# ScalarE takes the LN passes of a transformer block, and VectorE's program is put in another order

## The chip, the cores and the metric

One Trainium2 chip, one core. The time is that of one execution on the device in microseconds (us), median of several. Engines: TensorE (PE) multiplies, VectorE (DVE) and ScalarE (ACT) work on SBUF and PSUM, GpSimd (POOL) on SBUF, SyncE (SP) issues DMAs. Each runs its own program in order and waits on semaphores.

## The reference

A block with pre-LN attention and a routed FFN over x of 8 batches, 512 tokens, 128 channels:

```python
x = x + attn(layernorm(x))
x = x + ffn(layernorm(x))
# attn: 16 heads; q and one set of keys from low-rank latents (RMS-normed), rope;
#   a1 = causal softmax over keys k1 (latent), a3 = causal over kw, both 512x512 a head
#   scores = x @ w_imp; idx = sorted top_k(scores, 32); a2 = softmax over those 32 tokens
#   out = (g0*a1 + g1*a2 + g2*a3) @ w_proj, g = softmax(mean over tokens of x @ w_gate)
# ffn: probs = softmax(xt @ Wr + br) over 64 experts; each expert's column is sorted over
#   all 4096 tokens, summed in groups of 64, the best groups kept; fs = kept probs, normed
#   out = sum over experts of (silu(up) * gate * fs) @ Wdown + fs @ bdown
def _layernorm(x, axis=-1, eps=1e-5):
    m, v = mean(x), var(x)
    return (x - m) / jnp.sqrt(v + eps)
```

## The kernel before

Everything in the attention stage is float32. It runs over 8 batches and, in each, over 4 groups of 4 heads (`g` 0 to 3). A group is six units (`UNIT_QT`, `UNIT_ARMS`): a unit is 128 queries of 4 heads against the keys up to them, of both causal arms (units 0 and 1), or of one. In a unit:

- PE multiplies the scores of the 4 heads into PSUM banks 0 to 3 (L1150; in unit 0 also the 32 picked tokens, L1140), as soon as the exponentials of the unit before have read these banks.
- VectorE takes the row maxima (`row_max`, L1638), ScalarE exponentials with their sums (`exponentials`, L770), VectorE the reciprocals of the sums for one pair of heads (`one_over`, L1644), and GpSimd multiplies the probabilities by them (`normalise`, L601), two instructions for each pair.
- PE transposes the probabilities ("turns", L1165) into banks 4, 5 and 7, VectorE or ScalarE copies them out (`turned_out`, L1650, L760), PE multiplies them by the values (L1184), one unit later.

The banks 4, 5 and 7 are given out in turn: a tile needs the read of the tile three places before it (`UNIT_TILES`). In group 3 the tile `key` comes three places ahead of the second turn of unit 3, in group 2 `gl` does; `runs` and `t2` in group 1 are three ahead of the first two turns of group 2.

Between these stand the side tasks of the neighbouring batches, in an order written out by hand for each engine. VectorE's are: rope products (`q_turned` L1588, `k_turned` L1595, `shared_out`), whose two halves GpSimd adds (`sum_q` L607, `sum_k` L612, `sum_shared` L617); the LN of the batch before for the router (`norm_x2`, in group 0) and of the next batch (`norm_next`, in group 1), both by `norm` with the root by integer steps and three Newton rounds (`rsqrt`, L1472 to L1477, on 128x4 numbers); the gate logits (`gate_logits`, group 2) and roots of the latents (`roots`, group 2); the ranks of the 32 picked tokens (`top_round`, `ranks`, `one_hot`, `selT_out`, group 3); and the sorting of the router's probabilities of one batch, 45 passes of two instructions each (`sort(n)`: L2113 maxima, L2114 minima, tiles `parts`, from pass 36 on `runs`). `LATE = 27` is the pass at which a batch's sorting goes over to the next batch's groups 0 and 1. `Chain` is a helper that makes an instruction wait for the one before it.

The first batch has no sorting. After the eight batches comes the routed FFN (from about 1858 us), which the change does not touch.

## Time and profile before

| | |
|---|---|
| median of 3 runs | 2309.2 us (2307.37 to 2310.85) |
| profiled execution | 2304.72 us |
| its span, first to last instruction | 2302.9 us |
| granted TensorE clock, mean | 0.937 |
| VectorE, ScalarE, GpSimd busy | 1860.8, 1104.9, 1095.6 us |

Busy is the time an engine was executing. The granted clock is the share of full speed that TensorE was given; it has two levels here, 0.5 (1.2 GHz) and 1.0 (2.4 GHz). A wait of an engine counts only if it is on the path to the end.

### The profile page before, as it was taken

Reading aid. Unit: us, or ns where it says so; the run is one execution under the profiler, and the core shown is the slowest. Engines: PE = TensorE matmul, PEld = TensorE weight load, DVE = VectorE, ACT = ScalarE, POOL = GpSimd, SP = SyncE. Lnnn points to the kernel's source line nnn. Section 1 sums busy time; section 2 is a strip of 40 time slices with the busy share of each in tenths; the row PEclk is TensorE's granted clock in tenths of the full one; section 3 lists DMA queues with packets and bytes.
Section 4 is the critical chain, followed back from the end, with each engine's and each line's share of the span. In section 5 each row is a group of like instructions: output and inputs, shape, how many; then the busy total and the mean of one; then the engine's idle time right before and its main releaser. Section 6 shows DMA issues by size and latency. Waiting matters only on the chain.

```text
span 2302.9 us, 53991 instructions
## 1 busy us (share of the span) xinstructions
PE 2078.2 (90%) x21584; PEld 1393.4 (61%) x21584; DVE 1860.8 (81%) x3773; ACT 1104.9 (48%) x3087; POOL 1095.6 (48%) x1031
## 2 busy tenths in 40 slices
PE   4899999989998999899989998999899879995899
PEld 2566666656665666566656666666666544442898
DVE  5467699878987898789878987998798869998565
ACT  1445555545554554455445554555455458874000
POOL 1354555444544554445445544554455447785000
PEclk9899999889988998899889988998899989999899
DMA  4000000000000000000000000000000233432775
GB/s 119 2 2 2 2 7 6 2 2 6 6 2 2 6 6 2 2 6 6 2 2 6 7 1 2 6 6 2 1 6 6 88 96 155 161 159 84 236 228 166
DMA packets 34040, 92.61 MB, mean 40 GB/s; under 512 B 4544, under 2 KB 10432, under 8 KB 33536
## 3 DMA queue, kind: packets, MB, share of 16 engines
q1 hardware_dynamic: 20352, 53.50, 7.4%
q10 hardware_dynamic: 13440, 35.66, 3.9%
q8 instruction: 174, 2.85, 0.5%
q14 instruction: 74, 0.61, 0.1%
HBM read 47.86 MB, written 39.71 MB: 38 GB/s over the span
## 4 chain that ended last, share of the span: by engine, by line
PE 59%; DVE 30%; ACT 4%; issue 3%; POOL 1%; SPq 0%; DMA 0%; POOLq 0%; ACTq 0%; DVEq 0%
PE banks L1150 12%; PE banks L1165 9%; DVE nmax L1638 6%; PE banks L1184 5%; PE banks L1453 4%; PE banks L1140 4%; PE banks L1374 4%; PE banks L1378 3%; PE banks L1059 3%; DVE turnAB L1595 3%; ACT prob L770 2%; DVE parts L2113 2%; DVE pT L1650 2%; PE banks L1065 2%; DVE runs L2114 2%
## 5 line engine op out<-in xcount | busy, mean ns | idle before, releaser
L601 POOL TENSOR_TENSOR prob<-prob,rec 128x512 f32<-128x512 f32 (+2 forms) x768 | 695.8, 929 | 885.6 <-DVE rec L1644 885.5
L770 ACT ACTIVATE prob<-banks,nmax 128x128 f32<-128x128 f32 (+3 forms) x1024 | 529.0, 540 | 253.6 <-DVE nmax L1638 236.7
L1638 DVE TENSOR_REDUCE nmax<-banks 128x1 f32<-128x384 f32 (+6 forms) x576 | 402.2, 738 | 148.9 <-PE banks L1150 147.7
L1165 PE MATMUL banks<-cst,prob 128*128 128x128 f32 x2560 | 412.9, 293 | 102.6 <-POOL prob L601 29.4
L760 ACT ACTIVATE pT<-banks 128x512 f32<-128x512 f32 (+1 forms) x413 | 227.1, 560 | 576.5 <-PE banks L1165 575.5
L1165 PEld LDWEIGHTS banks<-cst,prob 128*128 128x128 f32 x2560 | 296.4, 147 | 324.8 <-issue 209.3
L1150 PE MATMUL banks<-kC,qC 32*128 32x384 f32 (+3 forms) x3072 | 278.3, 499 | 0.0
L1650 DVE COPY pT<-banks 128x512 f32<-128x512 f32 (+1 forms) x287 | 182.3, 635 | 63.6 <-PE banks L1165 63.0
L770 ACT ACTIVATION_READ_ACCUMULATOR prob<-banks,nmax 128x1 f32 x1024 | 224.6, 219 | 0.0
L1150 PEld LDWEIGHTS banks<-kC,qC 32*128 32x128 f32 x3072 | 157.4, 218 | 70.4 <-issue 48.7
L1184 PE MATMUL banks<-pT,v 128*32 128x128 f32 x5120 | 189.2, 286 | 7.1 <-DVE pT L1650 4.8
L1184 PEld LDWEIGHTS banks<-pT,v 128*32 128x32 f32 x5120 | 133.8, 113 | 79.7 <-issue 67.5
L1150 PE MATMUL banks<-shared,qC 32*128 32x128 f32 (+3 forms) x2048 | 178.4, 464 | 0.0
L2113 DVE TENSOR_TENSOR parts<-parts 128x128 f32<-128x128 f32 x297 | 157.6, 531 | 10.1 <-ACT parts L802 4.5
L2114 DVE TENSOR_TENSOR parts<-parts 128x128 f32<-128x128 f32 x297 | 158.6, 534 | 0.0
L1150 PEld LDWEIGHTS banks<-shared,qC 32*128 32x128 f32 x2048 | 90.6, 194 | 35.9 <-issue 21.1
L1059 PE MATMUL banks<-ql,wide 96*128 96x512 f32 x192 | 102.7, 617 | 5.0 <-DVE shared L1579 3.1
L1065 PE MATMUL banks<-xnTT,wide 128*128 128x512 f32 x192 | 100.3, 604 | 6.3 <-DVEq L183 6.3
L1644 DVE RECIPROCAL rec<-den 128x2 f32<-128x2 f32 (+1 forms) x384 | 59.7, 160 | 45.6 <-ACT prob L770 43.5
L1140 PEld LDWEIGHTS banks<-ksC,qC 32*128 32x128 f32 x3072 | 91.5, 192 | 6.9 <-issue 6.9
L1140 PE MATMUL banks<-ksC,qC 32*128 32x32 f32 x3072 | 95.2, 277 | 0.0
L1150 PE MATMUL banks<-k0N,qC 32*128 32x128 f32 (+3 forms) x1024 | 94.9, 441 | 0.0
(271 smaller groups left out, 3452.8 us busy)
## 6 DMA issues: line engine op xcount, KB each, us to landing
hidden_dram<-v ACTq DMA_DIRECT2D x32, 512.0 KB, 2.6
prob<-hidden_dram SPq DMA_DIRECT2D x22, 512.0 KB, 3.9
hidden_dram<-qC ACTq DMA_DIRECT2D x16, 512.0 KB, 2.6
hidden_dram<-kC ACTq DMA_DIRECT2D x16, 512.0 KB, 2.6
qC<-hidden_dram SPq DMA_DIRECT2D x11, 512.0 KB, 4.4
kC<-hidden_dram SPq DMA_DIRECT2D x11, 512.0 KB, 3.8
k0N<-hidden_dram SPq DMA_DIRECT2D x10, 512.0 KB, 4.4
v<-hidden_dram SPq DMA_DIRECT2D x10, 512.0 KB, 4.3
```

What stands on the lines that cost most here:

```text
L601: pool.tensor_tensor(p, p, rec[:, n % 2, h, 0:arms].unsqueeze(2).to_broadcast([P, arms, reach(n)]), ALU.mult).then_inc(normed[h].sem, 1)
L760: reads.done(b, g, name, act.activation(turned_to(n, k), turned_from(g, n, k), ACT.Copy))
L770: ins = act.activation(prob[:, n % 2, h, cols], banks[:, h, cols], ACT.Exp, bias=nmax[:, n % 2, h, a:a + 1], accum_out=den[:, n % 2, h, a: ...
L1059: pe.matmul(dst, wq[:, (g + 1) % NG, COMP[name]], ql[0:QL], start=True, stop=True).then_inc(pe_q.sem, 1)
L1140: pe.matmul(bank(h)[:, a:a + KEEP], qC[rows(h), par, c, tile(t)], ksC[rows(h), c], start=False, stop=True, skip_group_check=True, tile_pos ...
L1150: mm = pe.matmul(bank(h)[:, i * W_:(i + 1) * W_], qC[rows(h), par, c, tile(qt)], keys, start=False, stop=True, skip_group_check=True, tile ...
L1165: mm = pe.transpose(dst[:, tile(i * blocks(n) + j)], prob[:, n % 2, h, tile(j)], ident)
L1184: mm = pe.matmul(bank(6)[h * VD:(h + 1) * VD, tile(qt)], v13[:, par, arm, kb, h], pT[:, n % 2, h, a], start=(n == 0 and i == 0 and kb == 0 ...
L1638: dve.tensor_reduce(nmax[:, n % 2, at, 0:len(UNIT_ARMS[n])], scores_of(n, at), AX.X, ALU.max, negate=True)\
L1650: reads.done(b, g, f"t{n}{k}", dve.tensor_copy(turned_to(n, k), turned_from(g, n, k)))
L2113: dve.tensor_tensor(o[:, :, 0:d], lo, hi, ALU.max)
L2114: return dve.tensor_tensor(o[:, :, d:2 * d], lo, hi, ALU.min)
```

## The change

In the middle batches (1 to 6) VectorE no longer makes a normalised copy for the LN. It sums the rows (`norm_shared`, k = 0) and gives the negative mean; ScalarE takes the squares of row plus mean with their sums (`norm_squares`, behind the exponentials of unit 4); VectorE makes scale and shift from them (k = 1 and 2); ScalarE writes row times scale plus shift (`norm_scale`, behind the exponentials of unit 5). The first and last batches keep `norm`.

VectorE's order changes in every group: `one_over` stands as early in each unit as its exponentials allow, the sorting passes behind it; `gate_logits` and `one_hot` stand at the end of unit 3 instead of behind the row maxima of unit 4. GpSimd multiplies both pairs of units 3 and 4 before it does `normalise_picked`, `sum_shared`, `sum_k` and `latents`. The passes in groups 0 to 3 go from 10, 8, 12, 15 to 13, 10, 12, 10, and `LATE` becomes 22. PE's and SyncE's programs stay as they are.

```diff
--- before.py
+++ after.py
...
-LATE = 27
+LATE = 22
...
+    def skip(self, count):
+        self.n += count
+        self.eng.sem_inc(self.flag.sem, count)
...
+            def norm_squares(b, which):
+
+                act.wait_ge(mean_ready.sem, mean_ready.at(b - 1, which + 1))
+                if which:
+                    act.wait_ge(pe_x2T.sem, pe_x2T.at(b - 1, 1))
+                else:
+                    act.wait_ge(pe_selT.sem, pe_selT.at(b, 1))
+                rows_ = xres[:, (b + 2 * which - 1) * TT:(b + 2 * which) * TT, :]
+                for t in range(TT):
+                    ins = act.activation(xn[:, t], rows_[:, t], ACT.Square, bias=st[:, t:t + 1],
+                                         accum_out=st[:, 4 + t:5 + t])
+                ins.then_inc(var_ready.sem, 1)
+
+            def norm_scale(b, which):
+                act.wait_ge(scale_ready.sem, scale_ready.at(b - 1, which + 1))
+                rows_ = xres[:, (b + 2 * which - 1) * TT:(b + 2 * which) * TT, :]
+                for t in range(TT):
+                    ins = act.activation(xn[:, t], rows_[:, t], ACT.Identity, bias=st[:, 56 + t:57 + t],
+                                         scale=st[:, 8 + t:9 + t])
+                ins.then_inc(xn_ready.sem if which else x2_ready.sem, 1)
```

```diff
+                if g == 0 and not first and not last:
+                    norm_squares(b, 0)
+                if g == 1 and not first and not last:
+                    norm_squares(b, 1)
...
+                if g == 0 and not first and not last:
+                    norm_scale(b, 0)
+                if g == 1 and not first and not last:
+                    norm_scale(b, 1)
...
+            def norm_shared(step, rows, k, b, which):
+
+
+
+                mean, var, y, tmp = st[:, 0:4], st[:, 4:8], st[:, 8:12], st[:, 12:16]
+                if k == 0:
+                    step(dve.tensor_reduce(tmp, rows, AX.X, ALU.add))
+                    dve.tensor_scalar(mean, tmp, -1.0 / C, None, ALU.mult)\
+                        .then_inc(mean_ready.sem, 1)
+                if k == 1:
+                    dve.wait_ge(var_ready.sem, var_ready.at(b - 1, which + 1))
+                    step(dve.tensor_scalar(var, var, 1.0 / C, EPS_LN, ALU.mult, ALU.add))
+                    rsqrt(step, var, y, tmp, (0,))
+                if k == 2:
+                    rsqrt(step, var, y, tmp, (1,))
+                    step.skip(5)
+                    dve.tensor_tensor(st[:, 56:60], mean, y, ALU.mult).then_inc(scale_ready.sem, 1)
```

```diff
                 normalise(it, 3, 0)
+                normalise(it, 3, 1)
                 normalise_picked(it)
                 if g == 3 and sides:
                     sum_shared(b)
-                normalise(it, 3, 1)
 
                 normalise(it, 4, 0)
+                normalise(it, 4, 1)
                 if sides:
                     sum_k(b, g)
                 if g == 2 and kind != "last":
                     latents(b)
-                normalise(it, 4, 1)
 
                 normalise(it, 5, 0)
```

```diff
                     reads.without(b, g, "qX1")
-                sort(1)
+                one_over(it, 0, 0)
                 if start:
                     reads.without(b, g, "t53")
                 else:
                     turned_out(b, g, 5, 3)
-                one_over(it, 0, 0)
-                sort(0 if g == 3 and sides else 1)
                 one_over(it, 0, 1)
+                sort(1)
                 if sides:
                     q_turned(b, g, 1)
                 else:
                     reads.without(b, g, "qX2")
                 if g == 3 and sides:
                     top_round(chains["p"], b)
-                sort(0 if g == 3 and sides else 1)
+                sort(0 if g == 3 and sides else 2)
 
                 row_max(it, 1, 0)
                 row_max(it, 1, 1)
                 row_max(it, 1, 2, 3)
                 one_over(it, 1, 0)
                 turned_out(b, g, 0, 0)
+                one_over(it, 1, 1)
                 if g == 3 and sides:
                     top_round(chains["p"], b)
-                sort({0: 3, 1: 3, 2: 4 if last else 3, 3: 2 if sides else 4}[g])
+                sort({0: 2, 1: 2, 2: 2, 3: 1 if sides else 2}[g])
                 turned_out(b, g, 0, 1)
-                one_over(it, 1, 1)
+                sort({0: 1, 1: 1, 2: 2 if last else 1, 3: 1 if sides else 2}[g])
...
-                if g == 0 and not first:
-                    dve.wait_ge(*read_by(b, 0, "proj"))
-                    norm_x2(0, 1)
-                if g == 1 and not last:
-                    if not first:
-                        dve.wait_ge(pe_x2T.sem, pe_x2T.at(b - 1, 1))
-                    norm_next(0, 1)
-                if g == 2 and not last:
-                    squares(chains["p"], b, not first)
-                sort({0: 1, 1: 1, 2: 4 if last else 2, 3: 4}[g])
-
-                row_max(it, 4, 0)
-                row_max(it, 4, 1)
-                row_max(it, 4, 2, 3)
                 if g == 2 and last:
                     reads.without(b, g, "gl")
                 elif g == 2:
@@ -1836,29 +1881,40 @@
                     one_hot(b)
                 elif g == 3:
                     reads.without(b, g, "key")
+                if g == 0 and not first:
+                    dve.wait_ge(*read_by(b, 0, "proj"))
+                    norm_x2(0)
+                if g == 1 and not last:
+                    if not first:
+                        dve.wait_ge(pe_x2T.sem, pe_x2T.at(b - 1, 1))
+                    norm_next(0)
+                if g == 2 and not last:
+                    squares(chains["p"], b, not first)
+                sort({0: 2, 1: 1, 2: 4 if last else 0, 3: 1 if sides else 4}[g])
+
+                row_max(it, 4, 0)
+                row_max(it, 4, 1)
+                row_max(it, 4, 2, 3)
                 turned_out(b, g, 3, 1)
                 one_over(it, 4, 0)
-                if g == 0 and not first:
-                    norm_x2(2)
-                if g == 1 and not first:
-                    router_probs(chains["t"], b - 1)
-                    chains["t"].close()
                 if g == 2 and not last:
                     roots(chains["p"], (0,))
-                sort({0: 0, 1: 0, 2: 2 if last else 0, 3: 1 if sides else 2}[g])
-                turned_out(b, g, 3, 3)
-                if g == 1 and not last:
-                    if not first:
-                        dve.wait_ge(probs_ready.sem, probs_ready.at(b - 1, 1))
-                    norm_next(2)
+                one_over(it, 4, 1)
                 if g == 2 and not last:
                     roots(chains["p"], (1,))
-                sort({0: 0, 1: 0, 2: 1 if last else 0, 3: 1}[g])
+                turned_out(b, g, 3, 3)
                 if g == 3 and sides:
                     selT_out(b)
                 elif g == 3:
                     reads.without(b, g, "selT")
-                one_over(it, 4, 1)
+                if g == 0 and not first:
+                    norm_x2(1)
+                if g == 1 and not first:
+                    router_probs(chains["t"], b - 1)
+                    chains["t"].close()
+                if g == 1 and not last:
+                    norm_next(1)
+                sort({0: 1, 1: 1, 2: 3 if last else 1, 3: 2 if sides else 3}[g])
 
                 row_max(it, 5, 0)
                 row_max(it, 5, 1)
@@ -1868,23 +1924,19 @@
                     selected_out(b, g)
                 else:
                     reads.without(b, g, "sel")
+                one_over(it, 5, 0)
                 if g == 0 and not first:
-                    norm_x2(3)
+                    norm_x2(2)
+                one_over(it, 5, 1)
                 if g == 1 and not last:
-                    norm_next(3)
-                one_over(it, 5, 0)
-                one_over(it, 5, 1)
-                if g == 0 and not first:
-                    norm_x2(4)
-                if g == 1 and not last:
-                    norm_next(4)
+                    norm_next(2)
                 if g == 2 and not last:
                     top_round(chains["p"], b)
-                sort({0: 0, 1: 0, 2: 3 if last else 1, 3: 2}[g])
+                sort({0: 1, 1: 1, 2: 3 if last else 1, 3: 2}[g])
                 turned_out(b, g, 4, 3)
                 if g == 2 and not last:
                     top_round(chains["p"], b)
-                sort({0: 0, 1: 0, 2: 2 if last else 1, 3: 3 if sides else 2}[g])
+                sort({0: 0, 1: 0, 2: 2 if last else 2, 3: 1 if sides else 2}[g])
                 if g == 3 and sides:
                     chains["p"].close()
 
```

VectorE, unit 1 of group 1 in a middle batch (`runs`: sorting; `rec`: reciprocals; `pT`: copies of turns). Before:

```order
L1638 TENSOR_REDUCE nmax<-banks 128x2 x2
L1638 TENSOR_REDUCE nmax<-banks 128x4
L1644 RECIPROCAL rec<-den 128x4
L1650 COPY pT<-banks 128x2x256
L2113 TENSOR_TENSOR runs<-runs 64x16x16
L2114 TENSOR_TENSOR runs<-runs 64x16x16
L2113 TENSOR_TENSOR runs<-runs 64x32x8
L2114 TENSOR_TENSOR runs<-runs 64x32x8
L2113 TENSOR_TENSOR runs<-runs 64x64x4
L2114 TENSOR_TENSOR runs<-runs 64x64x4
L1650 COPY pT<-banks 128x2x256
L1644 RECIPROCAL rec<-den 128x4
```

After:

```order
L1690 TENSOR_REDUCE nmax<-banks 128x2 x2
L1690 TENSOR_REDUCE nmax<-banks 128x4
L1696 RECIPROCAL rec<-den 128x4
L1702 COPY pT<-banks 128x2x256
L1696 RECIPROCAL rec<-den 128x4
L2165 TENSOR_TENSOR runs<-runs 64x4x64
L2166 TENSOR_TENSOR runs<-runs 64x4x64
L2165 TENSOR_TENSOR runs<-runs 64x8x32
L2166 TENSOR_TENSOR runs<-runs 64x8x32
L1702 COPY pT<-banks 128x2x256
L2165 TENSOR_TENSOR runs<-runs 64x16x16
L2166 TENSOR_TENSOR runs<-runs 64x16x16
```

The second reciprocal moved from the end of the unit to the place behind the first copy, ahead of all passes.

VectorE, end of unit 3 and start of unit 4 of group 3. Before:

```order
L1644 RECIPROCAL rec<-den 128x2
L1650 COPY pT<-banks 128x384
L1638 TENSOR_REDUCE nmax<-banks 128x1 x2
L1638 TENSOR_REDUCE nmax<-banks 128x2
L1559 COPY key<-banks 128x4
L1561 TENSOR_TENSOR selm<-cst,key 128x128
```

After:

```order
L1696 RECIPROCAL rec<-den 128x2
L1702 COPY pT<-banks 128x384
L1611 COPY key<-banks 128x4
L1613 TENSOR_TENSOR selm<-cst,key 128x128
L1690 TENSOR_REDUCE nmax<-banks 128x1 x2
L1690 TENSOR_REDUCE nmax<-banks 128x2
```

The copy of `key` and the 0/1 matrix made from it (`selm`) moved ahead of the row maxima of unit 4.

VectorE, unit 5 of group 1: reciprocals and the second half of the LN's root. Before:

```order
L1475 SCALAR_TENSOR_TENSOR st<-st 128x4
L1476 TENSOR_TENSOR st<-st 128x4
L1477 SCALAR_TENSOR_TENSOR st<-st 128x4
L1475 SCALAR_TENSOR_TENSOR st<-st 128x4
L1476 TENSOR_TENSOR st<-st 128x4
L1477 SCALAR_TENSOR_TENSOR st<-st 128x4
L1644 RECIPROCAL rec<-den 128x2 x2
L1499 TENSOR_SCALAR xn<-xn,st 128x128 x4
L1650 COPY pT<-banks 128x512
```

After:

```order
L1696 RECIPROCAL rec<-den 128x2 x2
L1509 SCALAR_TENSOR_TENSOR st<-st 128x4
L1510 TENSOR_TENSOR st<-st 128x4
L1511 SCALAR_TENSOR_TENSOR st<-st 128x4
L1509 SCALAR_TENSOR_TENSOR st<-st 128x4
L1510 TENSOR_TENSOR st<-st 128x4
L1511 SCALAR_TENSOR_TENSOR st<-st 128x4
L1552 TENSOR_TENSOR st<-st 128x4
L2165 TENSOR_TENSOR runs<-runs 64x256
L2166 TENSOR_TENSOR runs<-runs 64x256
```

The six small steps stood ahead of the reciprocals and the four scalings behind them; now the steps, one product more and a sorting pass stand behind both reciprocals, and the scalings are gone.

## Rows read from the trace of the kernel before

**Rows 1.** Page: busy time of the engines; share of the chain that ended last.
```profile
PE 2078.2 (90%) x21584; PEld 1393.4 (61%) x21584; DVE 1860.8 (81%) x3773; ACT 1104.9 (48%) x3087; POOL 1095.6 (48%) x1031
...
PE 59%; DVE 30%; ACT 4%; issue 3%; POOL 1%; SPq 0%; DMA 0%; POOLq 0%; ACTq 0%; DVEq 0%
```

**Rows 2.** Stretches: group 3 of batch 0, groups 0 to 3 of batch 4.
```profile
core 0: us, PE busy (x) PEld busy (x) DVE busy (x) ACT busy (x) POOL busy (x), PEclk, DMA share, GB/s
221.90:275.70 53.80, 50.73 (x625) 34.25 (x624) 38.56 (x85) 29.15 (x88) 29.90 (x31) 1.00 0.01 2
960.30:1012.50 52.20, 48.44 (x604) 32.27 (x604) 48.65 (x104) 26.97 (x86) 25.92 (x26) 0.97 0.01 2
1012.50:1067.30 54.80, 49.96 (x618) 35.05 (x619) 48.94 (x103) 28.39 (x88) 28.15 (x27) 0.97 0.03 9
1067.30:1124.50 57.20, 54.14 (x627) 35.92 (x626) 47.37 (x103) 30.29 (x94) 29.08 (x30) 0.91 0.02 4
1124.50:1188.90 64.40, 57.94 (x626) 38.88 (x625) 49.56 (x112) 29.94 (x89) 30.46 (x30) 0.87 0.01 1
```

**Rows 3.** Waits: who <- for whom: us in total, times, longest us.
```profile
PE banks L1165 <- POOL prob L601: 29.4, 22, 2.1
...
PE banks L1165 <- DVE key L1559: 22.1, 7, 3.5
...
PE banks L1165 <- DVE gl L1533: 14.2, 7, 2.2
```

**Rows 4.** Timeline of PE, batch 4, groups 0, 1 and 3: start, us, what [idle before].
```profile
985.32 0.38 PE L1133 MATMUL banks<-maskb,identb 128*128 128x128 bf16 x4 [0.54 <-ACT prob L770]
...
1057.93 2.86 PE L1150 MATMUL banks<-kC,qC 32*128 32x512 f32 x24
...
1160.79 1.05 PE L1040 MATMUL banks<-cst,x2T 1*128 1x1 f32 x8
...
1170.03 0.90 PE L1165 MATMUL banks<-cst,prob 128*128 128x128 f32 x3 [3.52 <-DVE key L1559]
...
1177.74 5.48 PE L1150 MATMUL banks<-kC,qC 32*128 32x512 f32 x24
```

**Rows 5.** Stretches at half clock behind `gl` and `key`, columns as rows 2.
```profile
1108.00:1118.20 10.20, 10.20 (x53) 4.67 (x57) 7.22 (x18) 3.47 (x10) 6.14 (x6) 0.50 0.01 2
1169.40:1183.10 13.70, 13.07 (x71) 7.16 (x71) 3.21 (x12) 3.26 (x9) 6.55 (x5) 0.50 0.00 1
```

**Rows 6.** Timeline of DVE, batch 4, group 0, units 1 and 2.
```profile
976.51 0.18 DVE L1644 RECIPROCAL rec<-den 128x4 f32<-128x4 f32 x1 [0.76 <-ACT prob L770]
...
977.88 1.12 DVE L2114 TENSOR_TENSOR parts<-parts 128x128 f32<-128x128 f32 x1
979.04 0.29 DVE L2113 TENSOR_TENSOR parts<-parts 128x128 f32<-128x128 f32 x1
...
981.36 1.02 DVE L1638 TENSOR_REDUCE nmax<-banks 128x1 f32<-128x384 f32 x2 [0.61 <-PE banks L1150]
```

**Rows 7.** Timeline of POOL and DVE, batch 4, groups 0 and 3.
```profile
980.83 2.04 POOL L601 TENSOR_TENSOR prob<-prob,rec 128x512 f32<-128x512 f32 x2 [1.97 <-DVE rec L1644]
982.82 2.35 POOL L607 TENSOR_TENSOR qC<-turnAB 128x1024 f32<-128x1024 f32 x1
...
1004.35 2.27 DVE L1473 TENSOR_SCALAR st<-st 128x4 int32<-128x4 int32 x1
...
1162.16 2.34 POOL L617 TENSOR_TENSOR shared<-shared,tS 128x1024 f32<-128x1024 f32 x1
...
1162.23 2.42 DVE L2113 TENSOR_TENSOR parts<-parts 128x128 f32<-128x128 f32 x1
```

**Rows 8.** Timeline of ACT, group 0: the last exponential's sum in unit 1.
```profile
978.05 0.25 ACT L770 ACTIVATION_READ_ACCUMULATOR prob<-banks,nmax 128x1 f32 x1
```

**Rows 9.** Groups by form, busy us, mean ns; one line's min/median/max ns.
```profile
L770 ACT ACTIVATE prob<-banks,nmax 128x128 f32<-128x128 f32 x256 | 90.1, 392 | 16.9 <-DVE p L1625 16.3 <-ACTq L183 0.3
...
L1499 DVE TENSOR_SCALAR xn<-xn,st 128x128 f32<-128x128 f32 x64 | 47.1, 797 | 0.1
...
L1475 DVE SCALAR_TENSOR_TENSOR st<-st x72: 153/161/1111, 8.1 to 1881.0; 128x4 f32<-128x4 f32 x48, 128x8 f32<-128x8 f32 x24
```

More of the change, by code:

```diff
@@ L1713, in group, with norm_x2, norm_next @@
                     chains["p"] = Chain(dve, dve_p, b + 1)
-                def norm_x2(*parts_):
-                    for k in parts_:
-                        norm(chains["t"], rows_of(b - 1), k, x2_ready)
-                def norm_next(*parts_):
-                    for k in parts_:
-                        norm(chains["p"], rows_of(b + 1), k, xn_ready)
+                shared_norm = not first and not last
+                def norm_x2(k):
+                    if shared_norm:
+                        norm_shared(chains["t"], rows_of(b - 1), k, b, 0)
+                    else:
+                        for i in ((0, 1), (2,), (3, 4))[k]:
+                            norm(chains["t"], rows_of(b - 1), i, x2_ready)
+                def norm_next(k):
+                    if shared_norm:
+                        norm_shared(chains["p"], rows_of(b + 1), k, b, 1)
+                    else:
+                        for i in ((0, 1), (2,), (3, 4))[k]:
+                            norm(chains["p"], rows_of(b + 1), i, xn_ready)
                 def sort(count):
```

16 lines of the change are left out of this document (8 added, 8 removed).

## The prediction

> **What bounds the kernel now.** I read the busy shares and the chain that ended last first [rows 1]: TensorE (PE) is busy 90% and VectorE (DVE) 81%, and the chain is 59% PE and 30% DVE. Neither engine bounds alone, the loop through both does. Then one middle batch by stretches [rows 2]: its four groups take 52.2, 54.8, 57.2 and 64.4 us, together 228.6, and six of the eight batches are like it. Group 3 of batch 0, where VectorE has no sorting passes, does the same matmuls in 53.8 us at a granted clock of 1.00, against 64.4 at 0.87. Third, the waits [rows 3]: PE waits 22.1 us in 7 times (3.5 longest) for the copy of `key` and 14.2 in 7 (2.2 longest) for `gl`. The timeline shows what follows [rows 4]: after the 3.52 us without work the last scores of the unit take 5.48 us, against 2.86 for the same in group 1. The clock was at its half level (1.2 GHz) for about 10.2 us behind the wait for `gl` and 13.7 behind that for `key` [rows 5].
>
> The loop inside a unit is: scores on PE, row maxima on DVE, exponentials on ScalarE, scores of the next unit. PE fills the meantime with turns and projections. What decides is when VectorE arrives at the next row maximum.
>
> **Part 1, ranks and gate logits earlier: a gain.** The copies of `gl` and `key` now stand ahead of the row maxima of unit 4. `key` was multiplied at 1160.79 to 1161.84 and PE got past the copy at 1170.03 [rows 4]; now it is read some 7 us sooner, so the waits of 3.5 and 2.2 us go. The half-clock stretches behind them hold 13.07 and 10.20 us of PE work [rows 5], which at the full level would be at best half; not all of it is limited by the clock, so I take 6.0 and 4.4. Together 3.5 + 2.2 + 6.0 + 4.4 = 16.1 us a batch. The check is [rows 2]: 64.4 - 53.8 = 10.6 in group 3. Reciprocals that come earlier also free the turns that PE waited for in groups 1 and 3 (29.4 us in 22 waits [rows 3], up to 2.1), 3.7 us a batch. If all of it came back and nothing was lost: 16.1 + 3.7 = about 20 us a batch.
>
> **Part 2, LN to ScalarE: VectorE's work.** For each of 12 norms VectorE drops the copy, the subtraction, the square, its sum and the final scaling, the dearest, 4 x 0.80 = 3.2 us [rows 9], and gains one product of 128x4. That frees VectorE for at least 3.2 us, but not at the places where PE waits for it: the scaling stood in unit 5, with idle time behind it. ScalarE gains 8 activations of 128x128. Their form isn't in the trace. The nearest row is the exponential of that size, 0.39 us [rows 9]; bounds are 0.25 (an accumulator read alone [rows 8]) and 0.78 (twice the row). As ScalarE's neighbours overlap a little I take 0.35: 1.4 us for each four. ScalarE is busy 26.97 to 30.29 us in a group [rows 2] and the passes lie behind the exponentials, so their length is hidden. Their place is not free: the variance now comes 1.4 us behind the last exponential of unit 4, and behind unit 5 ScalarE waits for the scale, with `runs` and `t2` and the next group's turns queued behind it.
>
> The Trainium skill (ScalarE: Activation LUTs, "Step-by-step: what each stage is for") says the cost of an element doesn't depend on the function. By it the squares cost what the exponentials do; if they cost double, ScalarE would still be hidden and only the variance comes 1.4 us later.
>
> **Part 3, reciprocals first: where the loss is.** A VectorE instruction with two SBUF inputs (and the fp32 `tensor_scalar` too) stands still while GpSimd (POOL) runs one. A sorting instruction takes 0.29 us beside an idle POOL and 1.12 beside a normalisation [rows 6]; behind the 2.34 us addition that began 0.07 us before it one took 2.42 [rows 7]. So one sorting instruction passes for each POOL instruction. Row maxima and copies from PSUM keep their length. The old order let POOL work under row maxima; the new one issues the reciprocal, which sets POOL going, and puts the sorting right behind it.
>
> Unit 1 of group 0, worked out [rows 6]. Before: reciprocal 976.51, copy, three passes (six instructions, four of them free), copy, second reciprocal, idle 0.61, row maxima 981.36. The 2.35 us addition of `qC` started at 982.82 [rows 7] and ran under the row maxima. After: VectorE is ready for the second reciprocal at 977.2 and waits for the last exponential at 978.3 [rows 8], 1.0 idle. POOL is then busy without a break: normalisations to 980.9, the addition to 983.3. The two passes put behind the reciprocal are four instructions, which end at 979.0, 980.0, 981.0 and 983.3; copy 0.6, one free pass 0.5, row maxima at 984.4, 3.1 us late. PE's next scores follow the row maxima by 4.0 us (985.32 - 981.36), with 0.54 of waiting [rows 4]; now it waits some 3.4. In groups 1 to 3 PE has about 0.7 us more to do meanwhile, and the same lateness gives 2.6 to 2.9. Four groups: about 11 us.
>
> Unit 4 of groups 0 and 1: the root's chain ends in two integer steps that POOL holds up. Before, the second stood from 1004.35 for 2.27 us, until the addition of `kC` was through [rows 7], with two normalisations ahead of that addition. Now four are ahead of it, since the second reciprocal comes early: 2 x 1.02 = 2.0 us later, and the variance, which waits for ScalarE (4.0 us of exponentials and 1.4 of squares behind the row maxima), falls under them too, so that no step gets through earlier. Row maxima of unit 5 come 2.0 later, and the next group behind them, less what group 1's freed turns return. In group 2 the six small steps of the second half of the roots stand behind the second reciprocal, beside two normalisations and the addition, 2 x 1.02 + 2.35 = 4.4 us; in group 3 two passes there give 1.5. Together 2 x 2 + 4.4 + 1.5 = 10 us a batch.
>
> Unit 5 of group 1: seven small steps (0.16 us each when free) stand behind both reciprocals, beside four normalisations of 1.02 (2.04 for two [rows 7]). In the trace only one such step fell beside POOL; it took 1111 ns, against a median of 161 [rows 9]. If each waits, four take 4.1 and three 0.6: the scale is ready 4.7 us later, ScalarE scales to +6.1 and turns to `runs` and `t2` only then, and PE, which needs their banks for the first turns of group 2, waits some 2.7 us. If none waits, this term is 0. I take 2.7.
>
> In the Trainium skill, SBUF — State Buffer, "Who interferes with whom", the pair of ports is an exclusive lock, and whoever starts first has it for the whole instruction. By that all seven small steps are held however short they are (2.7 us); by the one row alone it could be chance. The longer instructions of the trace agree: 2.42 behind 2.34.
>
> **The sum.** Losses 11 + 10 + 2.7 and some 2 at the start of group 3 (top rounds and sorting beside POOL) = 25.7; gains 20; at an unchanged full clock +5.7 us a batch. Walked through unit by unit this leaves about eight waits of 2.6 to 3.6 us on PE in a batch. Waits of 3.5 and 2.2 had a fall of the clock behind them [rows 3, 5]; group 1 with a wait of 2.1 for POOL kept 0.97 [rows 2, 3]. A fall cost 4.4 and 6.0. Part of that is hidden where VectorE is the late one; if half of eight waits bring one and half of each is hidden, 4 x 5.2 / 2 = 10.4. So +16 us in each of 6 middle batches = 97, and 7 for the last batch, which has unit 1's new order three times with sorting; the first has no sorting and stays. The profiled execution took 2304.72 us (span 2302.9, 1.8 around it), 4.5 under the median of 2309.2. 2304.7 + 104 = 2408.7 in that execution; the median of the runs shown is 4.5 higher, so I forecast 2412, between the two.
>
> **Rivals.** (a) *The stalls go and the collisions are absorbed*, faster: VectorE has at least 3.2 us less work in two groups and 5 of 45 passes leave group 3 for groups 0 and 1. If unit 1's lateness is under the slack of the following units, 16 to 20 us a batch less half of 11 stay: -10 x 6 = 2249, and down to 2200 if nothing collides. For it: waits for `key` and `gl` surely go. Against it: PE waited 0.54 us behind unit 1 as it was [rows 4]. It decides at 20 us of new waits a batch. (b) *The waits come but the clock holds*: +5.7 x 6 + 7 = 41, 2350. Against: nearly equal waits brought falls. (c) *Every wait brings a fall*: 8 x 5.2 less a quarter = 31 more, 37 x 6 = 2530. Against: long half-clock stretches make PE the late engine and remove the next wait. (d) *No change*: losses cancel 20 us of gain, 2309. That the norms aren't moved at all is excluded: ScalarE's order has them, with no table load more.
>
> **Chances.** My forecast (2370 to 2480) 0.40, (a) 0.25, (b) 0.20, (c) 0.10, (d) 0.05. Within 0.2% (about what a measurement of this kernel can tell from no change) I give 0.04, faster 0.25, slower 0.71. The range takes (b), the forecast, and of (a) the upper half: 2250 to 2500; the likeliest's own is 2370 to 2480.
>
> **What the profile after would show.** Right: no PE wait for `key` or `gl`; a new PE wait for exponentials ahead of the scores of unit 3, about 3 us, in every group; sorting instructions at 0.5 to 0.6 us and more on average; the exponent step of the root at 2.3 us beside the addition of `kC`; small steps of 1 us; more half-clock stretches. Wrong: row maxima of unit 2 starting within 0.2 us of the scores' end, sorting instructions at 0.4 us, granted clock above 0.95 in all four groups, and group 3 at 54 us. Then (a) holds and the time is under 2280.

## The result, and where the time went

The changed kernel takes 2400.8 us (median of 4 runs, 2400.5 to 2401.3), the kernel before 2310.0 us in the same runs: ratio 1.0395, 95% interval 1.0377 to 1.0413. It is 91 us slower. The forecast was 2412, with 2370 to 2480 as the range of its own mechanism and 2250 to 2500 as the range over all. Its profiled execution has a span of 2399.5 us, 96.6 more than that of before.

The page of the changed kernel, busy time of the engines (before: [rows 1]):

```profile
PE 2113.9 (88%) x21584; PEld 1449.8 (60%) x21584; DVE 1895.8 (79%) x3663; ACT 1142.6 (48%) x3231; POOL 1093.5 (46%) x1031
```

VectorE (DVE) does 110 instructions less and is busy 35 us more: the instructions that are left take longer. In the stretches of batch 4 the loss is in groups 0 to 2, and group 3 gained. The columns and the first row, group 3 of batch 0, are those of [rows 2]; the four others are groups 0 to 3 of batch 4:

```profile
226.80:280.00 53.20, 51.05 (x626) 34.23 (x626) 39.18 (x82) 28.73 (x88) 30.00 (x31) 1.00 0.01 2
997.30:1056.00 58.70, 51.72 (x609) 36.60 (x608) 46.12 (x94) 28.42 (x92) 26.22 (x27) 0.91 0.01 2
1056.00:1120.00 64.00, 56.90 (x622) 40.84 (x622) 49.92 (x100) 31.34 (x99) 28.69 (x29) 0.85 0.02 6
1120.00:1180.60 60.60, 54.52 (x629) 38.38 (x628) 49.47 (x104) 32.89 (x100) 27.24 (x28) 0.92 0.02 6
1180.60:1239.60 59.00, 53.12 (x625) 35.93 (x624) 52.99 (x105) 29.07 (x88) 30.50 (x31) 0.96 0.01 2
```

Against 52.2, 54.8, 57.2 and 64.4 us [rows 2] these are +6.5, +9.2, +3.4 and -5.4: 13.7 in this batch. The six middle batches differ a little; their mean rose from 228.5 to 239.0, 10.5 each, 63 in all. The first three groups of the last batch, where the changed kernel starts them at 1713.9, 1774.9 and 1835.8 us and group 3 at 1893.9, take 180.0 us in place of 156.6, which is 23.4 more. The first batch has 3.8 more, and 6 lie behind.

PE's waits of the changed kernel (who, for whom: us in total, times, longest), to be read beside [rows 3]:

```profile
PE banks L1167 <- ACT prob L775: 34.3, 49, 3.0
PE banks L1139 <- DVE pT L1702: 25.7, 13, 2.9
PE banks L1264 <- DVE pT L1702: 23.4, 7, 3.5
...
PE banks L1199 <- DVE pT L1702: 19.6, 8, 3.1
...
PE banks L1218 <- issue: 14.0, 8, 1.8
```

The waits for `key` and `gl` are gone. (The 8.4 us that PE still waits for `gl`, once, lie in the first batch; the kernel before has 8.2 there.) In their place PE waits for copies `pT`, which VectorE has queued behind row maxima and sorting, and for exponentials, which need the row maxima. Unit 1 of group 0 shows the cause. Timeline of DVE in the changed kernel, batch 4 (start, us, what, idle time before):

```profile
1017.13 0.18 DVE L1696 RECIPROCAL rec<-den 128x4 f32<-128x4 f32 x1 [0.76 <-ACT prob L775]
1017.22 0.66 DVE L1702 COPY pT<-banks 128x512 f32<-128x512 f32 x1
1018.95 0.18 DVE L1696 RECIPROCAL rec<-den 128x4 f32<-128x4 f32 x1 [1.07 <-ACT prob L775]
1019.04 0.53 DVE L2165 TENSOR_TENSOR parts<-parts 128x128 f32<-128x128 f32 x1
1019.50 1.12 DVE L2166 TENSOR_TENSOR parts<-parts 128x128 f32<-128x128 f32 x1
1020.65 1.01 DVE L2165 TENSOR_TENSOR parts<-parts 128x128 f32<-128x128 f32 x1
1021.59 2.43 DVE L2166 TENSOR_TENSOR parts<-parts 128x128 f32<-128x128 f32 x1
1023.95 0.68 DVE L1702 COPY pT<-banks 128x512 f32<-128x512 f32 x1
1024.55 0.28 DVE L2165 TENSOR_TENSOR parts<-parts 128x128 f32<-128x128 f32 x1
1024.74 0.28 DVE L2166 TENSOR_TENSOR parts<-parts 128x128 f32<-128x128 f32 x1
1024.95 1.01 DVE L1690 TENSOR_REDUCE nmax<-banks 128x1 f32<-128x384 f32 x2
```

The same stretch of POOL (GpSimd) and of PE:

```profile
1017.39 4.13 POOL L606 TENSOR_TENSOR prob<-prob,rec 128x512 f32<-128x512 f32 x4 [4.51 <-DVE rec L1696]
1021.48 2.39 POOL L612 TENSOR_TENSOR qC<-turnAB 128x1024 f32<-128x1024 f32 x1
...
1024.72 0.64 PE L1218 MATMUL banks<-pT,v 128*32 128x128 f32 x16 [1.75 <-issue]
...
1028.83 0.38 PE L1167 MATMUL banks<-maskb,identb 128*128 128x128 bf16 x4 [1.56 <-ACT prob L775]
```

Each of the four sorting instructions that follow the second reciprocal ends 0.1 to 0.2 us behind one instruction of POOL (four normalisations of 1.03 us, then the addition); the fourth lies in the shadow of the 2.39 us addition. The row maxima of unit 2 start 7.8 us behind the first reciprocal (4.9 before [rows 6]), and PE stands still 1.75 and 1.56 us. The profile names no releaser for the first of these waits ("issue"); it ends 0.1 us behind the copy of 1023.95, whose `pT` the matmuls read.

The lateness is nearly the same in every group. In batch 4 the row maxima of unit 2 start 11.0, 11.7, 11.0 and 10.9 us behind those of unit 1, and 8.0 to 8.1 in experiment 3, where unit 1 has its old order: 3.0, 3.6, 2.9 and 2.9 us later.

### The profile page after: what moved, and what is told of

The parts are those of the page before. It is cut to its first block and busy times, and to the rows that moved or that the text cites. A ratio compares the mean times of both kernels' runs of the same rounds, so it can differ in the third digit from the quotient of the medians.

```text
span 2399.5 us, 54030 instructions
## 1 busy us (share of the span) xinstructions
PE 2113.9 (88%) x21584; PEld 1449.8 (60%) x21584; DVE 1895.8 (79%) x3663; ACT 1142.6 (48%) x3231; POOL 1093.5 (46%) x1031
## 5 line engine op out<-in xcount | busy, mean ns | idle before, releaser
L606 POOL TENSOR_TENSOR prob<-prob,rec 128x512 f32<-128x512 f32 (+2 forms) x768 | 687.9, 922 | 998.2 <-DVE rec L1696 998.2
L1184 PE MATMUL banks<-kC,qC 32*128 32x384 f32 (+3 forms) x3072 | 256.1, 469 | 0.0
L2166 DVE TENSOR_TENSOR parts<-parts 128x128 f32<-128x128 f32 x302 | 202.7, 671 | 0.0
L1184 PE MATMUL banks<-shared,qC 32*128 32x128 f32 (+3 forms) x2048 | 184.2, 479 | 0.0
L2165 DVE TENSOR_TENSOR parts<-parts 128x128 f32<-128x128 f32 x302 | 143.3, 475 | 10.1 <-ACT parts L828 4.5
L1174 PEld LDWEIGHTS banks<-ksC,qC 32*128 32x128 f32 x3072 | 133.9, 268 | 10.9 <-issue 10.9
L1174 PE MATMUL banks<-ksC,qC 32*128 32x32 f32 x3072 | 137.9, 344 | 0.0
L1099 PE MATMUL banks<-xnTT,wide 128*128 128x512 f32 x192 | 106.1, 635 | 13.7 <-DVEq L183 6.3
L1184 PEld LDWEIGHTS banks<-shared,qC 32*128 32x128 f32 x2048 | 96.0, 208 | 36.0 <-issue 21.1
```

The lines of the kernel that those rows point to most:

```text
L606: pool.tensor_tensor(p, p, rec[:, n % 2, h, 0:arms].unsqueeze(2).to_broadcast([P, arms, reach(n)]), ALU.mult).then_inc(normed[h].sem, 1)
L1099: pe.matmul(dst, wink[:, (g + 1) % NG, COMP[name]], xnT, start=True, stop=True).then_inc(pe_k.sem, 1)
L1174: pe.matmul(bank(h)[:, a:a + KEEP], qC[rows(h), par, c, tile(t)], ksC[rows(h), c], start=False, stop=True, skip_group_check=True, tile_pos ...
L1184: mm = pe.matmul(bank(h)[:, i * W_:(i + 1) * W_], qC[rows(h), par, c, tile(qt)], keys, start=False, stop=True, skip_group_check=True, tile ...
L2165: dve.tensor_tensor(o[:, :, 0:d], lo, hi, ALU.max)
L2166: return dve.tensor_tensor(o[:, :, d:2 * d], lo, hi, ALU.min)
```

## The experiments

Times are medians, ratios are to the kernel before in the same runs. Half-clock time is the sum of the stretches with a granted clock of 0.50. "A batch" is the mean of the six middle batches of the profiled execution; half-clock time and counts of waits are for the same six. Executions of one kernel lie up to 19 us apart (experiment 8: 2242.6 to 2261.4), and a figure by the batch comes from one of them, so differences of 1 to 2 us a batch between two kernels are not certain.

**1. The earlier reads alone.** The kernel before, the blocks with `gate_logits` and `one_hot` moved:

```
 turned_out(b, g, 2, 3)
+if g == 2: gate_logits(b)
+if g == 3: one_hot(b)
 ...
 row_max(it, 4, 2, 3)
-if g == 2: gate_logits(b)
-if g == 3: one_hot(b)
```

> The kernel before with one edit: the copies of gl and key stand ahead of the row maxima of unit 4. Theory (by the terms of the prediction): the waits of 3.5 and 2.2 us go and with them the half-clock stretches, 16.1 us in a batch, so 2309 - 97 = about 2212 us (ratio 0.958), granted clock of groups 2 and 3 above 0.95, group 3 near 54 us. Rival 1 (another wait takes the place at once, since VectorE's row maxima come later by the two copies): 2290 to 2310. Rival 2 (the waits go, the clock falls elsewhere): the 5.7 us alone, about 2275.

Measured 2284.7 us, 0.9899 (0.9883 to 0.9915): 3.1 us a batch, where the prediction had 16.1. The waits of this kernel:

```profile
PE banks L1165 <- POOL prob L601: 43.3, 29, 2.4
PE banks L1165 <- ACT v L748: 23.3, 20, 1.8
```

Before these two were 29.4 (22 times) [rows 3] and 12.6. The PE reaches the next needs sooner and waits there: 2.35 us for POOL and 1.78 for ScalarE, each with a half-clock stretch behind it. The sum of PE's waits over 0.3 us is 17.4 us a batch against 17.9, and half-clock time 26.2 against 34.1. So rival 1 took the waits; half-clock time fell by 7.9 us, where the prediction let the 23.9 of [rows 5] go. By group the gain is all behind `key`: group 3 fell from 64.4 to 60.6 us a batch and group 2 stayed (57.1 and 57.3), where the 2.35 us wait for POOL took the place of the 2.2 for `gl`.

**2 and 3. Unit 1.** Experiment 2 gives the kernel before the new order of unit 1, experiment 3 gives the changed kernel the old one. The edit of 2, that of 3 is its reverse:

```
 one_over(it, 1, 0)
 turned_out(b, g, 0, 0)
+one_over(it, 1, 1)
 if g == 3 and sides: top_round(chains["p"], b)
-sort({0: 3, 1: 3, 2: 4 if last else 3, 3: 2 if sides else 4}[g])
+sort({0: 2, 1: 2, 2: 2, 3: 1 if sides else 2}[g])
 turned_out(b, g, 0, 1)
-one_over(it, 1, 1)
+sort({0: 1, 1: 1, 2: 2 if last else 1, 3: 1 if sides else 2}[g])
```

> The kernel before with one edit: in unit 1 of each group the second reciprocal stands ahead of the sorting passes, as in the changed kernel. Theory: the four sorting instructions beside POOL's normalisations and the addition put the row maxima of unit 2 about 3 us late, 11 us a batch, and with the falls of the clock behind half of the waits about 16 a batch: 2309 + 16 x 6 + 8 = about 2413 us (ratio 1.045), or 2383 (1.032) if the clock holds. Rival (unit 1 has slack and the loss comes from units 4 and 5): within 2300 to 2320.

> The changed kernel with one edit: the order of unit 1 is that of the kernel before (three passes, the copy, then the second reciprocal). Theory: 11 us a batch come back, and some 5 of clock with them: 2401 - 16 x 6 - 8 = about 2297 us (0.995 of before), at least 2401 - 74 = 2327 if the clock falls stay. Rival (collisions of unit 4 take over the whole loss): 2380 to 2400.

Experiment 2: 2367.3 us, 1.0256 (1.0234 to 1.0277), 8.8 us a batch, less than either figure that was expected. Experiment 3: 2306.1 us, 0.9989 (0.9972 to 1.0006): 94.7 us come back, 13.3 a batch, between the two that were expected. By experiment 3 this one reordering is as large as the whole loss of 91 us, by experiment 2 (57.7 us) it is 63% of it. By group experiment 2 gives 3.1, 2.5, 2.0 and 1.1 us, experiment 3 gives 1.4, 6.4, 3.1 and 2.4. The two do not agree with each other, so what unit 1 costs depends on the waits beside it.

**4. Is it the idle time that brings the fall of the clock?**

```
-for t in range(TT):
+for t in [t for _ in range(3 if g == NG - 1 and kind == "mid" else 1) for t in range(TT)]:
     mm = pe.matmul(dst[:, tile(t)], ql[QL:P, tile(t)], wdv[...], start=True, stop=True, ...)
```

> The kernel before with useless work added: in group 3 of the middle batches the eight... the four matmuls of v1 (two instructions each in the profile) are run three times in place of once, 2.3 us more of PE work a batch, right ahead of the wait of 3.5 us for key; results are the same. Theory (the fall of the clock is brought by PE standing idle 3.5 us): the wait shrinks to 1.2 us, the half-clock stretch goes and the kernel is faster in spite of more work, by up to 6.0 x 6 = 36 us, so 2273 us (0.984). Rival 1 (the fall has nothing to do with the idle time): 2305 to 2315, half-clock stretch as before. Rival 2 (v1 comes late and ScalarE's exponentials behind it): 2315 to 2325.

Measured 2312.9 us, 1.0014 (1.0003 to 1.0026). In the timeline of PE the four matmuls (eight instructions) became 24, so the added work is 1.8 us, not 2.3, and the wait is half as long:

```profile
1173.44 2.94 PE L1087 MATMUL banks<-wide,ql 32*128 32x128 f32 x24
1178.10 0.90 PE L1165 MATMUL banks<-cst,prob 128*128 128x128 f32 x3 [1.72 <-DVE key L1559]
```

The stretch at half clock behind it, columns as in [rows 5]:

```profile
1177.10:1190.80 13.70, 12.70 (x71) 7.15 (x71) 4.46 (x12) 3.64 (x9) 6.43 (x5) 0.50 0.00 1
```

It is as long as before, 13.7 us [rows 5]. A shorter wait did not prevent the fall. Since 1.72 us were left, this doesn't show that waits have nothing to do with it; the cause stays open (below).

**5. Small steps moved to where POOL is idle.** Experiment 3's kernel; squares of ScalarE ahead of its exponentials of unit 4, the two halves of the root's chain ahead of the first reciprocals of units 4 and 5, and in group 2 the first half of the roots ahead of the row maxima of unit 4 (in short; VectorE's moves are in every batch that has these steps):

```
+norm_x2(1) / norm_next(1) / roots(1)
 one_over(it, 4, 0)
 one_over(it, 4, 1)
-norm_x2(1) / norm_next(1)
 ...
+norm_x2(2) / norm_next(2)
 one_over(it, 5, 0)
```

> The changed kernel with the old order of unit 1 (as in the third experiment, 2306 us), and besides: ScalarE's squares ahead of its exponentials of unit 4, where it stood idle 3.8 us; the first half of the root's chain ahead of the first reciprocal of unit 4 (POOL idle), the second half ahead of that of unit 5; in group 2 the first half of the roots ahead of the row maxima of unit 4. Theory (what is left in the third experiment are small steps that POOL holds up): the PE waits of 2.88, 3.53 and 2.32 us in groups 0, 1 and 2 go, 8.7 us a batch and half-clock time with them, 2306 - 52 = 2254 us (0.976 of before), down to 2220 with the clock. Rival (reciprocals that come 1 to 1.4 us later in units 4 and 5 put POOL's normalisations late, and PE waits for those): 2290 to 2310.

Measured 2276.2 us, 0.9854 (0.9821 to 0.9887), 2.7 us a batch (the profiled execution is the slowest of the four, 11 us over the median, so this is rather too little). It lies between theory and rival: waits over 1.5 us fell from 3.2 to 1.0 a batch, but half-clock time stayed (29.6 us against 30.2).

**6. LN back on VectorE.** Experiment 3's kernel with `shared_norm = False`, ScalarE's two functions left uncalled, and in group 1 VectorE waiting for the router's probabilities ahead of `norm_next(1)`.

> The third experiment's kernel (2306 us) with the LN passes back on VectorE, at the same places of the order: it tells what the move to ScalarE is worth alone. Theory: copy, subtraction, squares and scaling come back in groups 0 and 1, 4 to 5 us of VectorE each, part of it beside POOL and ahead of row maxima: 2 to 4 us in each of two groups, 2306 + 6 x 6 = about 2342 us (1.014 of before). Rival (idle time of VectorE in units 4 and 5 hides the passes, LN on ScalarE brings nothing): 2300 to 2312.

Measured 2353.4 us, 1.0186 (1.0161 to 1.0212): 47 us more than experiment 3, 6.9 a batch, and 11 more than was expected. The move to ScalarE is a gain, which the prediction had at nothing. It is measured at the places that the changed kernel gives these passes; what it would be at the places of the kernel before was not run. DVE there, unit 4 of group 0:

```profile
1022.81 0.96 DVE L1517 TENSOR_TENSOR sq<-xn 128x512 f32<-128x512 f32 x1
1023.81 0.69 DVE L1518 TENSOR_REDUCE st<-sq 128x4 f32<-128x512 f32 x1
```

**7. Is it POOL that holds VectorE?** The changed kernel with a shorter addition: from batch 1 on only 8 of 512 columns are added and the rest of the rotated queries is left out, so the output is not the reference's:

```
-pool.tensor_tensor(qC[:, (g + 1) % 2, 0:2], tA, tB, ALU.add)
+pool.tensor_tensor(qC[:, (g + 1) % 2, 0:2, 0:8], tA[:, :, 0:8], tB[:, :, 0:8], ALU.add)   # from batch 1
```

> The changed kernel with POOL's addition that makes the rotated qC cut to 8 of 512 columns from batch 1 on (the rest of the rotated queries is left out, so the output is not the reference's): the same instructions in the same order, only POOL is free 2.1 us sooner in unit 1. Theory (VectorE's two-input instruction is held while POOL runs): the fourth sorting instruction of unit 1 takes 0.3 in place of 2.43 us, the row maxima of unit 2 come 2.1 us sooner in 27 groups, PE's wait falls from 3.3 to 1.2: 2401 - 57 = 2344 us (1.015 of before), down to 2320 with the clock. Rival (the length of the queue on VectorE or PE's own work sets it, not POOL): 2390 to 2401.

Measured 2345.9 us, 1.0154 (1.0124 to 1.0184), 2 us from what was expected. DVE and POOL in unit 1 of group 0:

```profile
999.98 1.01 DVE L2167 TENSOR_TENSOR parts<-parts 128x128 f32<-128x128 f32 x1
1000.92 0.30 DVE L2168 TENSOR_TENSOR parts<-parts 128x128 f32<-128x128 f32 x1
1001.14 0.68 DVE L1704 COPY pT<-banks 128x512 f32<-128x512 f32 x1
...
1000.81 0.27 POOL L612 TENSOR_TENSOR qC<-turnAB 128x16 f32<-128x16 f32 x1
```

With nothing changed on VectorE its fourth sorting instruction takes 0.30 us in place of 2.43. The row maxima of unit 2 start 5.7 us behind the first reciprocal, in place of 7.8. It was POOL that held it, and 55 of the lost 91 us hang on the length of one addition, which overlaps one sorting instruction in each group.

**8. Unit 4.** Experiment 3's kernel, the second reciprocal of unit 4 last again, and POOL as before the change there (two edits at once, not told apart):

```
 one_over(it, 4, 0)
-one_over(it, 4, 1)
 ...
 sort({0: 1, 1: 1, 2: 3 if last else 1, 3: 2 if sides else 3}[g])
+one_over(it, 4, 1)
```

> The third experiment's kernel (2306 us) with the second reciprocal of unit 4 put last again, behind the roots and passes, and POOL's addition of kC ahead of the second pair of normalisations. Theory (the term for unit 4 of the prediction, 10 us a batch): the steps fall under two normalisations and the addition in place of four and the addition, row maxima of unit 5 come 2 us sooner in each of groups 0 to 2: 2306 - 6 x 6 = 2270 us, down to 2246 (10 x 6). Rival (the second reciprocal then comes 4 us later and PE waits for POOL's normalisation instead): 2300 to 2330.

Measured 2253.5 us, 0.9747 (0.9704 to 0.9789), inside what the theory gave: 52.6 us less than experiment 3, 7.4 a batch and 12.3 in the last batch (its profiled execution is the fastest of the four, 11 us under the median, so 7.4 may be up to 2 us too much). DVE in unit 4 of the changed kernel, and PE behind it:

```profile
1045.78 0.45 DVE L1547 TENSOR_SCALAR st<-st 128x4 f32<-128x4 f32 x1 [0.90 <-ACT xn L798]
1046.27 0.96 DVE L1506 TENSOR_SCALAR st<-st 128x4 int32<-128x4 int32 x1
1047.27 2.29 DVE L1507 TENSOR_SCALAR st<-st 128x4 int32<-128x4 int32 x1
...
1053.65 0.68 PE L1139 MATMUL banks<-cst,p 128*128 128x128 f32 x4 [2.88 <-DVE pT L1702]
```

A step on four columns waits 2.29 us for the addition of `kC`, and PE then waits 2.88 for a copy behind the row maxima. The held step alone is not new, it took 2.27 before [rows 7]; new is that two more normalisations and ScalarE's squares stand ahead of it. In batch 4 the row maxima of unit 5 start 10.4, 11.1, 12.4 and 10.0 us behind those of unit 4, in experiment 8 8.9, 9.5, 10.7 and 8.9, and in experiment 8 PE no longer waits for this copy.

**9 and 10. Parts of both.** Experiment 10 is the eighth kernel with `norm_squares` ahead of `exponentials(it, 4, 0, 1)`; experiment 9 moves besides the first half of the chain (groups 0 and 1) and of the roots (group 2) ahead of `one_over(it, 4, 0)` in the middle batches.

> The eighth experiment's kernel (2253 us) and besides, in the middle batches: ScalarE's squares ahead of its exponentials of unit 4; the first half of the root's chain (groups 0 and 1) and of the roots (group 2) ahead of the first reciprocal of unit 4, while POOL is idle. Theory (what is left are steps that POOL holds up between the two reciprocals of unit 4): the second reciprocal comes 1.5 to 2 us sooner in groups 0 to 2, PE's waits for POOL of 1.85, 2.44 and 1.45 us shrink to under 0.7: 2253 - 4 x 6 = about 2229 us (0.964 of before), down to 2210 with the clock. Rival (the first reciprocal 1.0 to 1.4 us later moves the same wait one turn ahead): 2250 to 2265.

> The eighth experiment's kernel (2253 us) with ScalarE's squares ahead of its exponentials of unit 4 and nothing else. Theory: the root's chain no longer waits for ScalarE (0.9 us of idle time of VectorE), but it stays beside POOL's work in unit 4, so that it is free only when the addition of kC is: same time as the eighth, 2245 to 2260. Rival (ScalarE's lateness sets the chain): 4 us a batch, about 2229.

Experiment 9: 2255.1 us, 0.9761 (0.9732 to 0.9790), the rival's time. Experiment 10: 2249.6 us, 0.9740 (0.9722 to 0.9758), the theory's "same". Against 10, experiment 9 has 0.7 waits over 1.5 us a batch in place of 3.0, and 13.3 us of waiting in place of 15.9, but 21.6 us at half clock in place of 9.7, and is 2.4 us a batch slower. This sets the slowest of the four executions of 9 beside the fastest of 10; the medians are 5.5 us apart, 0.9 a batch. The mean granted clock was lower in all four of 9 (0.947 to 0.957) than in any of 10 (0.963 to 0.965). The waits went as the theory said and the clock fell; that the clock alone took the gain back is the likely reading, not shown by an edit.

**11. The earlier reads where other waits are gone.** The eighth kernel with the two copies behind the row maxima of unit 4, the reverse of experiment 1.

> The eighth experiment's kernel (2253 us) with the copies of gl and key put back behind the row maxima of unit 4. It tells what the earlier reads are worth where other waits are gone. Theory by the prediction (16 us a batch): 2253 + 97 = 2350. By the first experiment (3.1 us a batch, since another wait takes the place): 2272. The ledger of the change closes with 3.1.

Measured 2285.4 us, 0.9893 (0.9877 to 0.9909): 31.9 us more than experiment 8; the batches of the two traces differ by 3.6, a sixth of the medians' difference is 5.3. (The first batch of this trace is 16.3 us longer as well; its cause is not known.) Far from 16 again, and again it is group 3 alone: 5.4 us longer (60.6 against 55.2), while group 2 is 1.1 shorter.

**12. Unit 5.** The tenth kernel:

```
+if g == 1 and shared_norm: norm_next(2)
 one_over(it, 5, 0)
 if g == 0 and not first: norm_x2(2)
 one_over(it, 5, 1)
-if g == 1 and not last: norm_next(2)
+if g == 1 and first: norm_next(2)
```

> The tenth experiment's kernel (2250 us) with the second half of the root's chain of group 1 ahead of both reciprocals of unit 5 in the middle batches (it stood behind them, beside POOL). Theory (the term for unit 5 of the prediction): four small steps are held by four normalisations, so ScalarE scales and turns to runs only at 1037.6 to 1040.3 and PE waits 1.98 us for it at 1040.37; with the steps first the scale comes some 3 us sooner and this wait goes: 2250 - 12 = 2238 us (0.969 of before). Rival (the first reciprocal of unit 5, 1.4 us later, delays turns that PE needs at once, or the wait is hidden where the clock falls): 2245 to 2256.

Measured 2231.3 us, 0.9668 (0.9643 to 0.9694): 18 us less than experiment 10, where 12 were expected, and the fastest of all, 7.1% under the changed kernel. In the tenth kernel ScalarE scales at 1037.62, turns to `parts` at 1039.94, and PE waits:

```profile
1037.62 1.65 ACT L806 ACTIVATE xn<-xres,st 128x128 f32<-128x128 f32 x4 [4.20 <-DVE st L1552]
...
1040.37 1.15 PE L1199 MATMUL banks<-cst,prob 128*128 128x128 f32 x8 [1.98 <-ACT parts L828]
```

In the twelfth the steps are free, ScalarE scales 0.66 us behind its exponentials, and this wait is gone. DVE and ACT there:

```profile
1026.88 0.16 DVE L1511 SCALAR_TENSOR_TENSOR st<-st 128x4 f32<-128x4 f32 x1
1027.08 0.17 DVE L1509 SCALAR_TENSOR_TENSOR st<-st 128x4 f32<-128x4 f32 x1
...
1027.98 1.65 ACT L806 ACTIVATE xn<-xres,st 128x128 f32<-128x128 f32 x4 [0.66 <-DVE st L1552]
```

The stretches of the twelfth, batch 4, groups 0 to 3, columns as above. All four are now under 55 us, the clock nearly full:

```profile
921.50:974.50 53.00, 50.20 (x605) 34.05 (x604) 43.15 (x93) 28.14 (x92) 25.87 (x26) 0.94 0.01 2
974.50:1028.00 53.50, 48.65 (x622) 33.51 (x621) 46.55 (x106) 31.40 (x100) 26.65 (x27) 1.00 0.02 7
1028.00:1082.20 54.20, 51.57 (x629) 35.61 (x628) 45.34 (x103) 33.59 (x100) 31.87 (x33) 0.97 0.03 7
1082.20:1136.80 54.60, 51.30 (x629) 34.30 (x628) 47.55 (x102) 28.16 (x86) 29.42 (x28) 1.00 0.01 1
```

## Why the prediction was right, and which terms were not

The direction, the place and the mechanism of the loss were right. The size is partly luck: four terms were off, and their errors cancel. Per middle batch:

- **Unit 1** (predicted 11, and some 5 of clock). The walk ended the four instructions 1.0, 1.0, 1.0 and 2.3 us apart and put the row maxima 3.1 us late; they took 0.53, 1.12, 1.01 and 2.43, and the row maxima are 3.0 later behind the first reciprocal (7.8 - 4.85). PE's 3.4 us came as 1.75 and 1.56, the second ahead of the scores of unit 3. Worth 13.3 by experiment 3, 8.8 by experiment 2. Experiment 7 shows the cause.
- **Unit 4** (predicted 10). 7.4 by experiment 8, or some 2 less. The row maxima of unit 5 are 1.5, 1.6, 1.7 and 1.1 us later than there, where the walk had 2, 2, 4.4 and 1.5: the term for group 2 was mis-sized.
- **Unit 5** (predicted 2.7). In the changed kernel PE waits for it once, 0.9 us. The four steps behind both reciprocals take 1.00, 0.96, 0.96 and 0.96 us, as forecast, and ScalarE scales only at 1122.56 (rows below). But the scores of the next group run at half clock at that time, 5.34 us, and hide it. In the tenth kernel, where they run at full clock, PE waits 1.98 for it, and experiment 12 gets it back. The mechanism was right, the cover was not foreseen.
- **Earlier reads** (predicted 16.1 of gain). 3.1 and 3.6 by experiments 1 and 11. This is the step that failed: "so the waits of 3.5 and 2.2 us go", and the half-clock time with them, was counted as if nothing stood behind. PE met the waits for POOL (2.35 us) and `v` (1.78) instead; the 6.6 for `gl` came to nothing and of the 9.5 for `key` some 4 to 5 came. The check by group 3 (64.4 - 53.8) compared with a batch that has no sorting, where VectorE is busy 38.56 us and not 49.56.
- **LN to ScalarE** (predicted 0). 6.9 by experiment 6. "Not at the places where PE waits for it" was wrong, at least for the new places: the square (0.96 us) and its sum (0.69) stand ahead of row maxima. The activations were estimated at 1.4 us for four and take 1.65, squares and scalings alike; one square takes 0.41 us beside the 0.39 of the exponential of that size.
- **The clock** (predicted 10.4 for new falls, against 10.4 that go). Half-clock time rose from 34.1 to 37.0 us a batch. Of "more half-clock stretches", a sign that the prediction named, the six middle batches show none: 29 begin there, 30 before, but they are longer. The whole run has 45 in place of 41. "Half of eight waits bring a fall" was close: in the six middle batches 20 of 48 waits over 1.5 us have one behind them.
- **The last batch** (predicted 7). 23.4. Only unit 1 was counted, which cost 10.4 there (experiment 3). Unit 4's order costs 12.3 (experiment 8), since its norm still runs on VectorE, with the squares now behind both reciprocals.

The ledger with measured terms: 228.5 - 3.1 (reads) - 6.9 (LN) + 13.3 (unit 1) + 7.4 (unit 4) = 239.2, against 239.0 in the trace. It leaves nothing for the reciprocals of the other units, for the passes moved between the groups and for `LATE`, none of which was run alone. That it closes this well is partly chance, for experiments 2 and 3 differ by 4.5 on the same edit, and 7.4 may be 2 too much. For a middle batch 16 were forecast and 10.5 came; of the 33 us too many in six batches 27 were covered by the 16 that the last batch had more and by 10 in the first batch and the tail.

The rows for unit 5, changed kernel, batch 4, end of group 1: DVE, ACT and PE.

```profile
1117.84 1.00 DVE L1509 SCALAR_TENSOR_TENSOR st<-st 128x4 f32<-128x4 f32 x1
...
1122.56 1.65 ACT L806 ACTIVATE xn<-xres,st 128x128 f32<-128x128 f32 x4 [4.84 <-DVE st L1552]
...
1119.98 5.34 PE L1174 MATMUL banks<-ksC,qC 32*128 32x32 f32 x96
```

Rival (a), the gains outweigh, lost to unit 1 alone: without it the kernel is 0.9989. Its mechanism was sound, and with units 1, 4 and 5 repaired it gave the 2231 us. The times of (b), 2350, (c), 2530, and (d), 2309, lie far outside the interval.

In the Trainium skill, SBUF — State Buffer, "Who interferes with whom", the pair of ports that VectorE shares with GpSimd is an exclusive lock for the whole instruction. The rows agree down to four columns: 0.96 to 1.04 us beside a normalisation and 2.29 beside the addition, 0.16 when POOL is idle.

## What to carry to other kernels

Before an instruction is moved that sets another engine going, look at what stands behind it in its own queue: work that the other engine holds up belongs ahead of it, and reads of PSUM, which it doesn't hold, behind it. The same row maxima, first beside the 2.35 us addition in the kernel before, then with POOL idle in experiment 7:

```profile
982.96 0.95 DVE L1638 TENSOR_REDUCE nmax<-banks 128x2 f32<-128x768 f32 x1
...
1003.67 0.94 DVE L1692 TENSOR_REDUCE nmax<-banks 128x2 f32<-128x768 f32 x1
```

But work put ahead also delays the engine that is set going: in unit 5 it brought 18 us (experiment 12), in unit 4 nothing (experiment 9).

A step of 0.16 us can cost 2.3, so it is the number of held instructions on the path that counts, not their length. A wait that is removed is worth only the distance to the next one: 5.7 us of waits and 10.4 us of clock were worth 3 to 5 here, and no sum over the trace gave that price; it took the edit alone, and even then unit 1 came out at 8.8 or 13.3 by the kernel around it.

## What the runs showed of the hardware

The fall of the clock does not follow the length of the wait ahead of it. In the middle batches of the changed kernel 24 waits of 1.56 to 1.76 us had no fall behind them and 20 of 24 of 2.27 to 3.54 us had one, from 3.4 to 13.7 us long. In the kernel before, twelve waits of 1.59 and 2.07 us had none and twelve of 2.16 and 3.52 all had one. But in experiment 4 each of six waits of 1.72 us had one, of 10.2 or 13.7 us, and in experiment 10 the waits of 1.86 and 1.98 us had none. Behind the 1.86 us wait there the granted clock is full:

```profile
1030.10:1040.00 9.90, 8.24 (x194) 7.46 (x194) 8.85 (x23) 5.15 (x16) 4.94 (x5) 1.00 0.06 15
```

Nor does a fall need such a wait: in the six middle batches of experiment 9 only 4 waits are over 1.5 us, and 29 stretches at half clock begin there, 21.6 us a batch; in the kernel before 12 of 30 begin at the waits for `gl` and `key`. What tells these cases apart was not settled, and with it stays open why experiment 9 shortened the waits and spent more time at half clock.
